# Attention and routed experts: closer program steps from values to scatter, other PSUM banks, other places for the last weight chunks

### Which function is being tuned?

```python
x = x + attention(layernorm(x), ctx, ctx)          # 16 heads of 16, bias on q, k, v and o
xn = layernorm(x)
logits = xn @ Wr.T                                 # 8 experts
top_v, top_i = top_k(softmax(logits), 2)           # two experts per token
top_v = top_v / sum(top_v)
for e in range(8):
    w_e = sum(where(top_i == e, top_v, 0))
    h = gelu(xn @ W1[e].T + b1[e])                 # 256 -> 1024
    out += (h @ W2[e].T + b2[e]) * w_e             # 1024 -> 256
return x + out
```

### Which lines change?

The offsets from the first values matmul to the scatter become smaller, and the exponentials come one step earlier after the scores (14 instead of 15). The ranks come after the pair weights. The transposed maxima, the logits and the ranks move from other banks into the two banks of the values. The second norm writes its rows into the buffer of the residual instead of over the attended rows. The last eight weight chunks take other steps, alternate between the two ring buffers in order of their number, and mix the two experts; each waits for the part of the attention buffers that it covers. The ring slot of a batch's queries and keys is (b + 1) % 3 instead of b % 3. The padding rows are stored once the last ranks are added, no longer after the table of tiles.

```diff
-FIRST, LAST = -52, H * (B - 1) + 86
-LAG_ST = 15
+FIRST, LAST = -52, H * (B - 1) + 72
+LAG_ST = 14
-PV, SUMMED, TURN, EVEN = (20, 24, 28, 32), (21, 25, 29, 33), (23, 27, 31, 35), (25, 29, 33, 37)
-OT, OT_OUT, X1, X1_ADD, X1_STORE = 39, 40, (49, 50), 51, 52
-RES_IN, RES_BIAS = 36, 48
-LN2, ROOT2, NORM2, SPLIT = (52, 54), 55, (57, 58), 59
-ROWT, ROWT_OUT, LOGIT, TOP, HOT, GAP_EXP = 63, 64, 69, (70, 71), 72, 73
-RANK, PLACE, WEIGHT, SCATTER = 74, (75, 76), (78, 79), (80, 81, 82, 83)
+PV, SUMMED, TURN, EVEN = (19, 23, 27, 31), (20, 24, 28, 32), (22, 26, 30, 34), (24, 28, 32, 36)
+OT, OT_OUT, X1, X1_ADD, X1_STORE = 37, 38, (40, 41), 42, 43
+RES_IN, RES_BIAS = 34, 38
+LN2, ROOT2, NORM2, SPLIT = (42, 43), 44, (45, 46), 47
+ROWT, ROWT_OUT, LOGIT, TOP, HOT, GAP_EXP = 50, 51, 53, (54, 55), 56, 56
+WEIGHT, RANK, PLACE, SCATTER = (58, 59), 61, (62, 63), (66, 67, 68, 69)
-W_HIGH = [-18 + 4 * n for n in range(NCH * PRE)] + [H * (B - 1) + 36 + 4 * n for n in range(NCH * (E - PRE))]
+CHUNKS = [(e, c) for e in range(PRE) for c in range(NCH)]
+CHUNKS += [(PRE, 3), (PRE + 1, 0), (PRE + 1, 1), (PRE, 0), (PRE, 1), (PRE + 1, 2), (PRE, 2), (PRE + 1, 3)]
+QSLOT = [(b + 1) % 3 for b in range(B)]
+W_HIGH = [-18 + 4 * n for n in range(NCH * PRE)]
+W_HIGH += [H * (B - 1) + at for at in (-10, 10, 14, 18, 22, 26, 34, 38)]
...
-        xn2 = x1
+        xn2 = x_res
...
-        bank_uses = {6: [("maxT0", MAXT[0], s_maxT_read, 2, 1), ("maxT1", MAXT[1], s_maxT_read, 2, 2), ("oT", OT, s_oT_read, 1, 1),
-                         ("rowT", ROWT, s_rowT_read, 1, 1), ("logit", LOGIT, s_logit_read, 1, 1), ("xT", XT, s_xT_read, 1, 1)],
-                     7: [("q", Q[0], s_q_read, 1, 1), ("x1", X1[0], s_x1_read, 1, 1), ("k", K[0], s_k_read, 1, 1),
-                         ("v", V_MM[0], s_v_out, 1, 1)]}
+        bank_uses = {4: [("values0", PV[0], s_o_read, 4, 1), ("values2", PV[2], s_o_read, 4, 3),
+                         ("maxT0", MAXT[0], s_maxT_read, 2, 1), ("maxT1", MAXT[1], s_maxT_read, 2, 2)],
+                     5: [("values1", PV[1], s_o_read, 4, 2), ("values3", PV[3], s_o_read, 4, 4),
+                         ("logit", LOGIT, s_logit_read, 1, 1), ("rank", RANK, s_rank_read, 1, 1)],
+                     6: [("oT", OT, s_oT_read, 1, 1), ("x1", X1[0], s_x1_read, 1, 1),
+                         ("rowT", ROWT, s_rowT_read, 1, 1), ("xT", XT, s_xT_read, 1, 1)],
+                     7: [("q", Q[0], s_q_read, 1, 1), ("k", K[0], s_k_read, 1, 1), ("v", V_MM[0], s_v_out, 1, 1)]}
...
                 if (b := batch_at(g, RES_IN)) is not None:
                     if b > 0:
-                        sp.wait_ge(s_x1_read, b)
+                        sp.wait_ge(s_row_parts, b)
...
-            sp.wait_ge(s_table, 3)
+            sp.wait_ge(s_pad_at, 1)
             sp.wait_ge(s_pad_out, 16)
             for e in range(0, E, 2):
                 row = sp.value_load(pad_at[0:1, e:e + 1], min_val=0, max_val=E * REG - P)
                 sp.dma_start(routed[ds(row, P), :], pad[:, :]).then_inc(s_pad_out, 16)
             sp.wait_ge(s_pad_out, 16 * (E + 1))
+            sp.wait_ge(s_table, 2)
             sp.wait_ge(s_scattered, 64 * B)
...
                     if (b := batch_at(g, NORM2[j])) is not None:
                         act.wait_ge(s_rstd2, b + 1)
-                        act.wait_ge(s_x1_out, 16 * (b + 1))
...
                 if (n := chunk_at(g, W_HIGH)) is not None:
-                    e, c = divmod(n, NCH)
-                    act.wait_ge(s_w_in[c % 2], 32 * e + 16 * (c // 2 + 1))
+                    e, c = CHUNKS[n]
+                    act.wait_ge(s_w_in[n % 2], 16 * (n // 2 + 1))
+                    if e >= PRE and c < 2:
+                        act.wait_ge(*((s_st_mm, H * (B - 1)) if e == PRE else (s_pv_mm, 4 * (B - 2))))
+                    if (e, c) == (PRE, 2):
+                        act.wait_ge(s_st_mm, H * B)
+                    if e == PRE + 1 and c >= 2:
+                        act.wait_ge(s_pv_mm, 4 * (B - 3 + c))
                     hi = halves(e, c)[0]
-                    A(hi, staged(c, hi), ACT.Copy, scale=WS).then_inc(s_w_high, 1)
+                    A(hi, staged(n, hi), ACT.Copy, scale=WS).then_inc(s_w_high, 1)
...
                 if (b := batch_at(g, X1_ADD)) is not None:
...
                     if b > 0:
-                        dve.wait_ge(s_row_parts, b)
+                        dve.wait_ge(s_x1_out, 16 * b)
+                        dve.wait_ge(s_xn2_done, 2 * b)
...
-            V.tensor_copy(pad_at[:, :], base[0:1, :]).then_inc(s_table, 1)
+            V.tensor_copy(pad_at[:, :], base[0:1, :]).then_inc(s_pad_at, 1)
```

More of the change, by code:

```diff
@@ L182, in cross_attention_moe @@
         OT_b = [bank[i][:, N:2 * N].rearrange("p (j c) -> p j c", j=JT) for i in (4, 5)]
-        J_b = [bank[6], bank[7]]
         def semaphore(name):
             return ctx.enter_context(nc.semaphore(name))
-        s_acc_pad_out, s_b1_in, s_b2_in, s_base_set, s_bo_in, s_bo_mm = (
-            semaphore(n) for n in ("acc_pad_out", "b1_in", "b2_in", "base_set", "bo_in", "bo_mm"))
+        s_acc_pad_out, s_pad_at, s_b1_in, s_b2_in, s_base_set, s_bo_in, s_bo_mm = (
+            semaphore(n) for n in ("acc_pad_out", "pad_at", "b1_in", "b2_in", "base_set", "bo_in", "bo_mm"))
         s_bo_ready, s_both_hot, s_bqkv_in, s_bv_wide, s_const_set, s_consts = (
@@ L226, in cross_attention_moe @@
         s_max_row_in = [semaphore(f"max_row_in{i}") for i in range(2)]
[L228 to L238, removed]
+        maxT_at = bank[4][0:16, 0:P]
+        rank_at = bank[5][:, 0:3 * E]
+        logit_at = bank[5][:, 0:JT * E]
         def head_at(g, lag):
@@ L260, in halves, with staged @@
             return [both_at[:, :, s, :] for s in range(2)]
-        def staged(c, like):
-            return stage[:, c % 2, :] if len(like.shape) == 2 else stage[:, c % 2, :].rearrange("p (m w) -> p m w", w=C)
-        bank_uses = {6: [("maxT0", MAXT[0], s_maxT_read, 2, 1), ("maxT1", MAXT[1], s_maxT_read, 2, 2), ("oT", OT, s_oT_read, 1, 1),
-                         ("rowT", ROWT, s_rowT_read, 1, 1), ("logit", LOGIT, s_logit_read, 1, 1), ("xT", XT, s_xT_read, 1, 1)],
-                     7: [("q", Q[0], s_q_read, 1, 1), ("x1", X1[0], s_x1_read, 1, 1), ("k", K[0], s_k_read, 1, 1),
-                         ("v", V_MM[0], s_v_out, 1, 1)]}
+        def staged(n, like):
+            return stage[:, n % 2, :] if len(like.shape) == 2 else stage[:, n % 2, :].rearrange("p (m w) -> p m w", w=C)
+        bank_uses = {4: [("values0", PV[0], s_o_read, 4, 1), ("values2", PV[2], s_o_read, 4, 3),
[5 more added lines that the diff above has]
+                     7: [("q", Q[0], s_q_read, 1, 1), ("k", K[0], s_k_read, 1, 1), ("v", V_MM[0], s_v_out, 1, 1)]}
         def bank_of(name):
@@ L312, in _, with load_weights @@
             sp.dma_start(out[TOK:TOK + P, :], pad[:, 0:C]).then_inc(s_acc_pad_out, 16)
-            def load_weights(e, c):
-                n = NCH * e + c
+            def load_weights(n):
+                e, c = CHUNKS[n]
                 if n >= 2:
@@ L319, in load_weights @@
                     sp.wait_ge(s_w_low, n - 1)
-                sp.dma_start(stage[:, c % 2, :], w12[e, :, c * CH:(c + 1) * CH]).then_inc(s_w_in[c % 2], 16)
+                sp.dma_start(stage[:, n % 2, :], w12[e, :, c * CH:(c + 1) * CH]).then_inc(s_w_in[n % 2], 16)
             def split_heads_back(parts, stacked, which, back):
@@ L343, in _ @@
                         sp.wait_ge(s_st_mm, H * (b - 2))
-                    split_heads_back(q_st[b], Qs[:, b % 3, :, :], (0, 0, 1), s_q_back)
+                    split_heads_back(q_st[b], Qs[:, QSLOT[b], :, :], (0, 0, 1), s_q_back)
                 if (b := batch_at(g, K_STORE)) is not None:
@@ L356, in _ @@
                         sp.wait_ge(s_st_mm, H * (b - 2))
-                    split_heads_back(k_st[b], Ks[:, b % 3, :, :], (0, 1, 0), s_k_back)
+                    split_heads_back(k_st[b], Ks[:, QSLOT[b], :, :], (0, 1, 0), s_k_back)
                 for i in range(2):
@@ L363, in _ @@
                                 at = (s * JT + j) * 4
-                                sp.dma_start(Qs[s * HR + R3:s * HR + R3 + 1, b % 3, 4 * i:4 * i + 4, j * P:(j + 1) * P],
+                                sp.dma_start(Qs[s * HR + R3:s * HR + R3 + 1, QSLOT[b], 4 * i:4 * i + 4, j * P:(j + 1) * P],
                                              mrow[at:at + 4, i, :]).then_inc(s_max_row_in[i], 16)
@@ L373, in _ @@
                 if (n := chunk_at(g, W_LOAD)) is not None:
[L374 to L378, removed]
+                    load_weights(n)
                 if g == H * (B - 1) + 34:
@@ L421, in attend_scores @@
                 for j in range(JT):
-                    last = mm(S_b[h % 2][:, j, :], Qs[at, b % 3, h // 2, j * P:(j + 1) * P],
-                              Ks[at, b % 3, h // 2, :], start=True, stop=True)
+                    last = mm(S_b[h % 2][:, j, :], Qs[at, QSLOT[b], h // 2, j * P:(j + 1) * P],
```

(73 more changed lines are left out.)

### Where does the old version spend its time?

One profiled execution on the slowest core, in us unless ns is written; L12 is line 12 of the kernel. 1 busy time (PEld: TensorE's weight loads), 2 busy tenths in 40 slices (PEclk: granted clock), 3 DMA queues, 4 the chain that ended last, 5 costly groups with the idle time before them and its releaser, 6 DMA issues. The chain is left out here.

```text
span 515.1 us, 13928 instructions
## 1 busy us (share of the span) xinstructions
PE 421.2 (82%) x4592; PEld 318.6 (62%) x4592; DVE 354.6 (69%) x802; ACT 272.6 (53%) x665; POOL 178.9 (35%) x176
## 2 busy tenths in 40 slices
PE   0866978999989978984210899999999999999990
PEld 0543434555545534442210799999999999999990
DVE  4145688798998798446764277677777777677670
ACT  2353379779876676574420544544544544544540
POOL 6322412236255633544653022322322322322322
PEclk9977589899999999677655899999999999999996
DMA  5388576778825322128714222332332333333222
GB/s 157 100 237 265 141 192 187 188 196 237 208 76 151 115 75 86 44 82 272 218 70 142 56 32 47 55 54 46 55 53 48 56 49 49 55 52 47 45 32 22
DMA packets 52309, 55.29 MB, mean 107 GB/s; under 512 B 5904, under 2 KB 46992, under 8 KB 52112
## 3 DMA queue, kind: packets, MB, share of 16 engines
q1 hardware_dynamic: 44512, 44.26, 30.7%
q0 software_dynamic: 7152, 9.57, 11.4%
q10 hardware_dynamic: 576, 0.56, 0.3%
HBM read 37.06 MB, written 17.24 MB: 105 GB/s over the span
## 5 line engine op out<-in xcount | busy, mean ns | idle before, releaser
L1082 POOL DMA_INDIRECT out_x<-area x39 | 60.7, 1556 | 172.4 <-DVE area L976 166.4
L800 DVE TENSOR_REDUCE maxima<-banks 128x2 f32<-128x512 f32 x128 | 86.9, 686 | 22.4 <-PE banks L422 20.9
L657 ACT ACTIVATE area<-banks 128x512 f32<-128x512 f32 x128 | 75.4, 595 | 40.5 <-PE banks L434 38.4
L742 ACT ACTIVATE area<-banks,bias 128x128 f32<-128x128 f32 x312 | 84.9, 381 | 5.7 <-PE banks L597 1.4
L733 ACT ACTIVATE area<-bank 128x512 f16<-128x512 f16 x39 | 23.4, 599 | 118.3 <-PE bank L579 118.3
L616 PE MATMUL bank<-expert_weights,area 128*128 x312 | 85.1, 273 | 0.8 <-DVE area L959 0.8
L617 PE MATMUL bank<-expert_weights,area 128*128 x312 | 85.1, 273 | 0.0
L618 PE MATMUL bank<-expert_weights,area 128*128 x312 | 85.1, 273 | 0.0
L957 DVE TENSOR_SCALAR area<-area 128x512 f16<-128x512 f32 x78 | 34.9, 447 | 55.9 <-ACT area L742 55.8
L422 PE MATMUL banks<-area,expert_weights 48*128 48x256 f16 x256 | 51.2, 291 | 12.0 <-DVE maxima L800 12.0
L847 DVE SCALAR_TENSOR_TENSOR expert_weights<-weights_in,expert_weights 128x1024 f16<-128x1024 f32 x32 | 40.7, 1273 | 24.3 <-ACT expert_weights L720 24.3
(11 more groups left out here) (142 smaller groups left out, 926.9 us busy)
## 6 DMA issues: line engine op xcount, KB each, us to landing
weights_in<-in_w SPq DMA_DIRECT2D x32, 512.0 KB, 4.5
area<-routed_rows SPq DMA_DIRECT2D x39, 136.0 KB
expert_weights<-q_parts SPq DMA_DIRECT2D x48, 64.0 KB
area<-k_parts SPq DMA_DIRECT2D x48, 64.0 KB, 3.4
x_in<-in_x SPq DMA_DIRECT2D x8, 256.0 KB, 3.2
area<-in_ctxT SPq DMA_DIRECT2D x8, 256.0 KB, 3.0
q_parts<-area SPq DMA_DIRECT2D x8, 256.0 KB, 2.5
k_parts<-area SPq DMA_DIRECT2D x8, 256.0 KB
```

Of the source, the lines that this page charges most:

```text
L657: A(Pe[:, h % PR, :, :], T_b[h % 2], ACT.Exp, scale=float(D) ** -0.5).then_inc(s_exp_done, 1)
L742: A(h32[:, m, :], up_b[t % 2][:, m, :], ACT.Gelu, bias=b1_s[:, ds(e * MC + m, 1)], scale=1 / (XS * WS)).then_inc(s_gelu_done, 1)
L800: V.tensor_reduce(mx[:, :].rearrange("p (i s j h) -> p i s j h", i=2, s=2, j=JT)[:, h // 8, h % 2, :, h % 8 // 2], S_b[h % 2], X, ALU.max) ...
L1082: G.indirect_dma_start(out=out[:, :], out_offset=bass.IndirectOffsetOnAxis(ap=xr[:, t % XB, R_ID:R_ID + 1].bitcast(u32), axis=0), in_=y[:, ...
```

### What were the times without the change?

| what | before |
|---|---|
| median of 3 runs | 518.62 us (513.72 to 520.78) |
| the profiled execution's own time | 516.89 us |
| its span in the trace | 515.1 us |
| PE busy | 421.2 us (82%) |
| DVE (VectorE) busy | 354.6 us (69%) |
| ACT (ScalarE) busy | 272.6 us (53%) |
| POOL (GpSimd) busy | 178.9 us (35%) |

### What happened to the run time?

The kernel now needs 5.6% more time.

The changed kernel takes 542.53 us (median of 4 runs, 542.0 to 546.48), and the kernel before 516.17 us in the runs beside it (511.76 to 520.78): a ratio of 1.0557 with a 95% interval of 1.0448 to 1.0666. It is slower by 5.6%. In two of the experiments one of two runs, the profiled one, had a lower mean granted clock (0.86 against 0.892, 0.805 against 0.868) and a longer time, so that their times are given singly.

The account below looks back on a forecast made before the run. The prediction took VectorE as the limit in the steady head loop, with a long drain behind it. Its terms, -10.7 - 2 - 3 + 4 = -11.7 us, gave about 507 us, range 498 to 517.

Parts of the forecast that it names:

- The shorter drain: Drain after the head loop: 13 fewer steps at 0.82 us save 10.7 us, six weight copies moved out save 2 us.
- The pads: Behind the scatter: padding rows stored once ranks are known, so the last scatter becomes the gate, about 3 us less.
- The loop's price: Head loop: nearly one batch more of routing and two or three weight copies among the score steps cost 4 us.
- The way to the other side: Closer steps and shared banks make TensorE wait about twice a batch, 22 us back, about 529 us; chance of slower 0.07.

### Why was the prediction wrong?

The prediction was 507 us (498 to 517) with a sum of -10.7 - 2 - 3 + 4 us from the kernel before, and the kernel took 542.53 us, 5.6% more than the kernel before. The main cause is the head loop, the stretch from the first exponential to the last: it grew by 41.9 us, and when two side effects of the new offsets on TensorE were undone together, the kernel took 33.6 us less.

**The shorter drain: right.** Thirteen steps fewer at 0.82 us, and six weight copies out of the drain, were to make the way from the last values matmul to the last batch's first scatter 12.7 us shorter. It went from 39.6 to 24.75 us, 14.8 us less; how much of that is the copies' was not measured apart. Of the eight late copies, two still run behind the last exponential and four between the end of the scores at 253.1 us and the last exponential at 271.0, where VectorE is busy for 10.8 of 17.9 us.

**The pads: right in direction.** With the padding rows stored as soon as the ranks are known, the last scatter was to become the gate. From the start of the last scatter to the first expert matmul it is 8.0 us instead of 10.1, a gain of 2.1 us for the 3 forecast. The last scatter did not become the gate: it landed 2.8 us after its start, at 304.5 us, and the pads still land last, at 305.3.

**The loop's price: the step that failed.** "Nearly one batch more of routing and two or three weight copies fall among the score steps, where VectorE is the limit, 4 us by my estimate." The last exponential came 41.7 us later, and VectorE was not the limit any more: between 100 and 150 us its busy time fell from 45.99 to 39.05 us. The estimate added up VectorE's work and left out what the new offsets do to TensorE. Two things did it, almost equally, and neither alone is the cause:

- The shared banks and the new offsets put the transposes of the maxima, the ranks and the transposed values one program step behind VectorE's division that frees or fills what they need (the division of the turned values by their sums). TensorE waited 21.5 us for that one line. With the division one step earlier and nothing else changed the waits were gone, and the kernel took 523.92 us, 18.6 us less. The two figures are close in part by chance: other waits took the place of most of these, and of the 19.0 us by which the head loop became shorter only 5.0 were idle time of TensorE and 14.0 its busy time, at a higher clock.
- The exponentials' lag went from 15 to 14 steps. A step computes the scores of one head and the transposed scores, which the exponentials read, of the head that many steps back, and a head's parity decides in which half of the partitions its operands lie. An odd lag pairs heads of opposite parity in a step, whose matmuls use different rows of TensorE's array and start 0.01 us apart; an even lag pairs heads on the same rows, and the two matmuls of the second kind follow those of the first: 0.61 us instead of 0.40 a step at the full clock. With the lag back at 15 and nothing else changed the kernel took 526.12 us, 16.4 us less. The lag of 14 put alone into the kernel before gave 550.75 and 583.46 us, against 516.97. That the lag does this is shown; that it does so by the rows and not by the PSUM banks, which the parity picks too, is argued, and no lag but 14 and 15 was run.

With both undone the kernel took 508.88 us, 1.3% faster than the kernel before and inside the predicted range. What the forecast saw was there, and what it left out cost 33.6 us. The last exponential still came 8.2 us later than before, twice the 4 us that were forecast for the extra work among the heads. In that stretch VectorE is busy for 11.7 us more than before and TensorE for 0.8, which fits the forecast's reason, VectorE as the limit, with too small a size; no run took it apart.

The Trainium skill describes the second point in "TensorE: Matmul & The Clock Gate", in the table of the section "Why this matters for your kernels": operands sliced into distinct groups of partitions land in distinct row groups and run concurrently, with starts up to 4 ns apart. The traces here agree for opposite halves, with starts 0.00 to 0.01 us apart; two decimals are too coarse to test the 4 ns.

**The way to the other side: half of it named.** It was that closer steps and shared banks make TensorE wait about twice a batch, 1.4 us each time, for 22 us, ending at 529 us. The waits on VectorE's division were 21.5 us in 16 waits, two a batch and 1.3 us each, so the mechanism and its size were right, though the gain from undoing them was mostly busy time. A chance of 7% for a slower kernel was too low: the step offsets in the diff show every one of these links at a distance of one, though not every one of them waited. The lag was not considered at all, though the slice by parity stands in both functions that issue the matmuls.

The Trainium skill's "PSUM — Partial Sum Buffer" says in "PSUM bank collisions raise a hardware error" that two engines must not be in one bank and the same 32 partitions at once, even at different columns. Each use of a shared bank in this kernel carries a wait for its previous user, which fits. No run here tried it without the wait; that the wait binds is what the 21.5 us show.

**The clock.** The mean granted clock was 0.902 before, 0.869 after, 0.908 with the division earlier, 0.888 with the lag at 15 and 0.905 with both. In the changed kernel it is 0.50 between 210 and 220 us, where four matmuls of the output projection take 2.07 us that take 1.13 at the full clock. Between the first and the last exponential it was 0.94 before, 0.84 after, 0.92 with the division earlier, 0.87 with the lag at 15 and 0.93 with both. It moved with the two causes; how much of each one's price is the clock's was not measured apart.

### What carries over to other kernels?

In a program of fixed step offsets, list for each buffer the distance from the instruction that frees it to the next instruction that takes it, and leave two steps where the engine that waits has other work behind the wait and the engine that frees the buffer comes to it late in its own step. Where operands lie in halves of the partitions by parity, as here, keep a lag between two kinds of matmuls in a step odd, or their running side by side is lost without a sign in the list of waits: it shows only as busy time. When busy time of an engine grows with the same instructions (421.2 to 450.5 us here), look at the starts of neighbouring instructions and at the granted clock before looking for waits.

### What did the runs show that was not expected?

TensorE can sit at half its clock without any idle time in the trace. With the lag of 14 alone in the kernel before, it was busy for 20.00 of every 20 us from 80 to 160 us at a granted clock of 0.50 (1.2 GHz); in the 20 us ahead of that it was busy for 19.05 us, at 0.50 too, and from 40 to 60 us for 14.17 us, at 0.70. From 180 to 220 us, busy for 18.56 and 20.00 of 20 us, it was granted the full clock. The two runs of that kernel, 550.75 and 583.46 us, lie 32.7 us apart, against 5.7 us between the extremes of the seven runs of the kernel before beside it.
